# Transposing the two halves of the probabilities apart, and running the scores six tiles ahead instead of eight

## The chip, the cores and the metric

The kernel runs on one core of a Trainium2 chip. The metric is the device time of one execution in microseconds; three executions were timed, and their median counts. A core has five engines with a queue of instructions each, called here PE (TensorE, matrix products), DVE (VectorE), ACT (ScalarE), POOL (GpSimd) and SP (SyncE). They run beside each other and are ordered only by semaphores. SP computes nothing here: it issues DMAs, which 16 DMA engines carry out.

## What is computed

The input `x` is 4 sequences of 1024 tokens with 128 features. Four blocks follow each other: a 16-head attention whose heads are mixed before and after the softmax, a small feed-forward over 64 chosen tokens of each sequence, a second attention, and the feed-forward again. The change touches only the first attention:

```python
qkv = x @ Wqkv.T + bqkv                                    # x is layer-normed
q, k, v = split(qkv); q = apply_rope(q); k = apply_rope(k) # (b, 16 heads, 1024, 8)
logits = einsum('bhid,bhjd->bhij', q, k) * SCALE
logits = einsum('bhij,gh->bgij', logits, Wpre)             # mix of heads
attn = softmax(logits, axis=-1)
attn = einsum('bhij,gh->bgij', attn, Wpost)                # mix of heads
out = einsum('bhij,bhjd->bhid', attn, v)
x = x + out @ Wout.T + bout
```

Both mixes are taken out of the 1024 x 1024 matrices. For a mixed head g, the logits are one product over all 128 features of `q` scaled by a column of `Wpre`. The mix behind the softmax becomes a product of head g's probabilities with all of `v`, scaled by row values of `Wpost`, summed over the heads.

## The kernel before, in words

`attend_a` does this in 512 tiles: 4 sequences x 16 heads x 8 blocks of 128 queries. The text counts tiles by T and heads by G = T // 8. For one tile:

- PE computes 128 x 1024 scores, `scores(T)`: 6 matmuls of 512 columns (L311, L312, L315), since q and k are each split into a high and a low half-precision part. The scores go to one of three buffers in PSUM.
- DVE takes the negated row maximum (`row_max`, L410). ACT computes the exponentials (`exponentiate`, L361) into `probs`, and then their high half-precision part (`high`, L369) into `parts[:, T % 4, 0]`. DVE computes what is left, the low part (`low`, L416), into `parts[:, T % 4, 1]`.
- SP issues a DMA transpose (L292) that turns both parts, 128 x 2048 two-byte numbers (512 KB), into the ring `pT`.
- PE multiplies the turned parts by the two parts of scaled v, `times_v(T)`: 24 matmuls (L329, L331, L333). A column of ones gives the row sums.
- DVE inverts the row sums of two tiles at once (`invert`, L425). ACT scales the two outputs out of PSUM (`evict`, L378). POOL adds them to `acc` (`add`, L477).

Once for each head, ACT and DVE make the scaled high and low parts of q (L353, L401), and POOL makes the scaled v (`scale_v` L453, `high_v` L461, `low_v` L467). `low_v` consists of two instructions, and the second raises the semaphore `vlo_made`, for which PE waits ahead of `times_v` of the head's first tile.

The order on each engine is written out by hand. PE runs `scores(0)` to `scores(AHEAD_A - 1)`, and from then on `scores(T + AHEAD_A)` and `times_v(T)` by turns. DVE, ACT and POOL run a loop over i, in which the front work (maximum, exponentials, parts, scaled q, scaled v) is tied to i, and the back work (`invert`, `evict`, `add`) belongs to the pair of tiles that is `AHEAD_A` + 2 (for `add` `AHEAD_A` + 4 or 5) behind i. So with a smaller `AHEAD_A` each back step stands earlier against the tile that it works on, and in the same place against the front work.

The second attention also has DMA transposes on SP (L587, into `b_sent_pT`). They are of 128 x 256 two-byte numbers, 64 KB each.

Three rings tie the engines together. `high(T)` waits until the transpose of tile T - 4 has landed (`RING_P` = 4, through `wait_turned`). The transpose of T waits until `times_v(T - RING_T)` is done. `scores(T)` waits for the exponentials of T - 3. Also, `times_v(T)` of an even T waits until the pair of tiles T - 4 and T - 3 has been evicted.

Of the kernel before, what the change touches and what calls it, by code (L numbers as in the profile page):

```python
# [38 lines left out]
TURN_BANKS = 2  # L39
PSCALE = 2.0 ** 14  # L40
TILES_A = NB * HA * TPB
AHEAD_A, RING_T, RING_P = 8, 8, 4
GT_RING = 4
LN_EPS, RMS_EPS = 1e-5, 1e-6

# [207 lines left out]
def attend_a(st, qT, kh, kl, v, wpre, wpost, acc):  # L253
# [5 lines left out]
    with ExitStack() as s:  # L259
        probs = st.sb(s, "a_probs", [P, RING_P, SEQ])  # L260
        parts = st.sb(s, "a_parts", [P, RING_P, 2, SEQ], F16)
        pT = st.sb(s, "a_pT", [P, RING_T, 2, JB, P], F16)
# [13 lines left out]
        hi_ready, lo_ready = st.sem("a_hi_ready"), st.sem("a_lo_ready")  # L276
        turned = [st.sem(f"a_turned{i}") for i in range(RING_T)]
# [3 lines left out]

        def wait_turned(eng, T):

            eng.wait_ge(turned[T % RING_T], 16 * (T // RING_T + 1))

        @block.sync
        def _(sp):
            for T in range(TILES_A):
                if T >= RING_T:
                    sp.wait_ge(pv_done, T - RING_T + 1)  # L290
                sp.wait_ge(lo_ready, T + 1)
                sp.dma_start_transpose(pT[:, T % RING_T].rearrange("p a j q -> p (a j) q"),  # L292
                                       parts[:, T % RING_P].rearrange("p a c -> p (a c)")).then_inc(
                    turned[T % RING_T], 16)

        @block.tensor
        def _(pe):
# [20 lines left out]
            def times_v(T):  # L318

                G, t = T // TPB, T % TPB  # L320
                if t == 0:
                    pe.wait_ge(vlo_made, G + 1)
                if T >= 4 and T % 2 == 0:
                    pe.wait_ge(evicted, T - 2)
                wait_turned(pe, T)
                out = out_ps[:, T // 2 % 2, T % 2, :]
                for j in range(JB):
                    hi, lo = pT[:, T % RING_T, 0, j, :], pT[:, T % RING_T, 1, j, :]
                    pe.matmul(out[:, 0:D + 1], hi, vs[:, G % 2, 0, j, 0:D + 1], start=j == 0, stop=False,  # L329
                              skip_group_check=True)  # L330
                    pe.matmul(out[:, 0:D], hi, vs[:, G % 2, 1, j, 0:D], start=False, stop=False,  # L331
                              skip_group_check=True)
                    last = pe.matmul(out[:, 0:D + 1], lo, vs[:, G % 2, 0, j, 0:D + 1], start=False,  # L333
                                     stop=j == JB - 1, skip_group_check=True)
                last.then_inc(pv_done, 1)
# [9 lines left out]
        def _(act):  # L345
# [18 lines left out]
            def high(T):  # L364

                act.wait_ge(exp_done, T + 1)
                if T >= RING_P:
                    wait_turned(act, T - RING_P)
                act.activation(parts[:, T % RING_P, 0, :], probs[:, T % RING_P, :], ACT.Copy,  # L369
                               scale=PSCALE).then_inc(hi_ready, 1)  # L370
# [1268 lines left out]
```

## Time and profile before

| | |
|---|---|
| median of 3 runs | 2519.22 us (2517.87 to 2522.26) |
| time of the profiled execution | 2519.22 us |
| span of its instructions | 2517.4 us |
| PE busy | 2198.9 us, 87% of the span |
| DVE busy | 2116.7 us, 84% |
| ACT busy | 1817.7 us, 72% |
| POOL busy | 1239.9 us, 49% |
| DMA share, queue of SP | 73.0% of 16 engines' span |

The loop over the 512 tiles takes the span from about 78 to 1505 us, more than half of the whole. Busy shares over the whole span mix this loop with other stages, so they don't tell what bounds it. A row of a timeline gives start, duration, engine, line, what is written and read, how many instructions, and in brackets how long the engine stood idle before it and what released it. Ends of matmuls are modelled: one matmul overlaps the next, and what counts is the distance of their starts.

### The profile page before, as it was taken

What the parts mean: (1) busy time and instruction counts of PE and PEld (TensorE: products, weight loads), DVE (VectorE), ACT (ScalarE), POOL (GpSimd) and SP (SyncE); (2) the same over time, 40 slices, a digit from 0 to 9 for tenths busy, and PEclk for the clock granted to TensorE, in tenths of its full rate; (3) what the DMA queues carried; (4) which work ended last, traced back from release to release, by engine and by line L of the source; (5) the groups of instructions that cost most, each with busy time, mean ns of one, the idle gap of its engine ahead of it and who ended that gap; (6) DMA issues with size and microseconds to landing.
All of it is one profiled execution on the core that took longest, in us unless ns stands there. A gap on an engine that the chain in (4) does not pass through costs nothing. (4 is left out here: it accounts for less than half of the span.)

```text
span 2517.4 us, 62298 instructions
## 1 busy us (share of the span) xinstructions
PE 2198.9 (87%) x22572; PEld 1502.4 (60%) x22572; DVE 2116.7 (84%) x3170; ACT 1817.7 (72%) x2658; POOL 1239.9 (49%) x1482
## 2 busy tenths in 40 slices
PE   5899999999999999999999983556899999999464
PEld 3466667666667666667666663442455555555444
DVE  6899999999999999999999967755899999996674
ACT  1788888888888888888888860115899999996011
POOL 3444444444444444444444443200888888885120
PEclk9999999999999999999999996659899999999766
DMA  2799999999999999999999990006232222221001
GB/s 91 123 192 193 192 186 193 192 192 190 190 192 193 188 192 193 187 193 191 193 190 188 193 172 24 0 8 218 61 72 70 69 71 70 69 69 40 24 1 34
DMA packets 1183690, 333.53 MB, mean 132 GB/s; under 512 B 1145968, under 2 KB 1174512, under 8 KB 1183216
## 3 DMA queue, kind: packets, MB, share of 16 engines
q1 hardware_dynamic: 1182320, 326.97, 73.0%
q10 hardware_dynamic: 1152, 3.62, 0.4%
q8 instruction: 142, 2.33, 0.4%
q14 instruction: 76, 0.62, 0.1%
HBM read 30.57 MB, written 14.68 MB: 18 GB/s over the span
## 5 line engine op out<-in xcount | busy, mean ns | idle before, releaser
L329 PE MATMUL a_out_ps<-a_vs,a_pT 128*128 128x129 f16 x4096 | 726.0, 221 | 48.2 <-ACT a_own_out L378 46.7
L416 DVE SCALAR_TENSOR_TENSOR a_parts<-a_probs,a_parts 128x1024 f16<-128x1024 f32 x512 | 653.2, 1276 | 115.5 <-ACT a_parts L369 115.5
L333 PE MATMUL a_out_ps<-a_vs,a_pT 128*128 128x129 f16 x4096 | 724.4, 219 | 0.0
L331 PE MATMUL a_out_ps<-a_vs,a_pT 128*128 128x128 f16 x4096 | 724.3, 218 | 0.0
L361 ACT ACTIVATE a_probs<-a_score_ps,a_negmax 128x1024 f32<-128x1024 f32 x512 | 572.1, 1117 | 164.9 <-DVE a_negmax L410 164.9
L410 DVE TENSOR_REDUCE a_negmax<-a_score_ps 128x1 f32<-128x1024 f32 x512 | 621.3, 1213 | 2.5 <-PE a_score_ps L315 2.4
L369 ACT ACTIVATE a_parts<-a_probs 128x1024 f16<-128x1024 f32 x512 | 543.4, 1061 | 0.6 <-DMA a_pT<-a_parts 0.6
L329 PEld LDWEIGHTS a_out_ps<-a_vs,a_pT 128*128 128x128 f16 x4096 | 396.5, 97 | 146.1 <-ACT a_own_out L378 99.7
L331 PEld LDWEIGHTS a_out_ps<-a_vs,a_pT 128*128 128x128 f16 x4096 | 403.0, 98 | 44.6
L477 POOL TENSOR_TENSOR acc<-acc,a_own_out 128x256 f32<-128x256 f32 x256 | 248.3, 970 | 351.9 <-DVE a_parts L416 346.5
L311 PE MATMUL a_score_ps<-kh,a_qs 128*128 128x512 f16 x1024 | 388.6, 379 | 10.3 <-DVE a_qs L401 7.0
L333 PEld LDWEIGHTS a_out_ps<-a_vs,a_pT 128*128 128x128 f16 x4096 | 393.8, 96 | 0.0
L831 POOL TENSOR_SCALAR b_probs<-b_probs,b_rden 128x1024 f32<-128x1024 f32 x256 | 288.0, 1125 | 213.4 <-DVE b_rden L761 211.8
L312 PE MATMUL a_score_ps<-kl,a_qs 128*128 128x512 f16 x1024 | 388.9, 380 | 0.0
L755 DVE TENSOR_REDUCE b_negmax<-b_score_ps 128x1 f32<-128x1024 f32 x256 | 312.1, 1220 | 35.6 <-PE b_score_ps L633 31.8
L315 PE MATMUL a_score_ps<-kh,a_qs 128*128 128x512 f16 x1024 | 305.0, 379 | 0.0
L467 POOL TENSOR_TENSOR a_vs<-a_vtmp,a_vs 128x512 f16<-128x512 f32 x128 | 204.0, 1594 | 201.1 <-DVE a_parts L416 130.3
L722 ACT ACTIVATE b_probs<-b_score_ps,b_negmax 128x1024 f32<-128x1024 f32 x256 | 286.4, 1119 | 12.7 <-DVE b_negmax L755 11.3
L646 PE MATMUL b_turn_ps<-b_ident,b_probs 128*128 128x128 f32 x1792 | 282.2, 280 | 0.2
L646 PEld LDWEIGHTS b_turn_ps<-b_ident,b_probs 128*128 128x128 f32 x1792 | 203.9, 141 | 96.5 <-issue 40.7
L453 POOL TENSOR_TENSOR a_vtmp<-v,wpost 128x512 f32<-128x512 f32 x128 | 162.9, 1273 | 195.2 <-DVE a_parts L416 195.1
L733 ACT COPY b_pT<-b_turn_ps 128x512 f32<-128x512 f32 x320 | 186.8, 584 | 38.5 <-PE b_turn_ps L646 38.4
(200 smaller groups left out, 2737.0 us busy)
## 6 DMA issues: line engine op xcount, KB each, us to landing
a_pT<-a_parts SPq DMA_TRANSPOSE x512, 4.9
b_qs<-q_parts SPq DMA_DIRECT2D x128, 64.0 KB, 2.0
b_ks<-k_parts SPq DMA_DIRECT2D x128, 64.0 KB, 1.8
q_parts<-b_parts SPq DMA_DIRECT2D x32, 128.0 KB, 1.9
k_parts<-b_parts SPq DMA_DIRECT2D x32, 128.0 KB, 1.9
v_parts<-b_v_all SPq DMA_DIRECT2D x4, 1024.0 KB, 4.6
b_vs<-v_parts SPq DMA_DIRECT2D x32, 128.0 KB, 2.0
b_sent_pT<-b_sent_parts SPq DMA_TRANSPOSE x256, 2.3
```

Source lines behind the costliest of these rows:

```text
L311: pe.matmul(to, qhi, kh[:, kc], start=True, stop=False)
L312: pe.matmul(to, qhi, kl[:, kc], start=False, stop=False)
L315: last = pe.matmul(to, qlo, kh[:, kc], start=False, stop=True)
L329: pe.matmul(out[:, 0:D + 1], hi, vs[:, G % 2, 0, j, 0:D + 1], start=j == 0, stop=False, skip_group_check=True)
L331: pe.matmul(out[:, 0:D], hi, vs[:, G % 2, 1, j, 0:D], start=False, stop=False, skip_group_check=True)
L333: last = pe.matmul(out[:, 0:D + 1], lo, vs[:, G % 2, 0, j, 0:D + 1], start=False, stop=j == JB - 1, skip_group_check=True)
L361: act.activation(probs[:, T % RING_P, :], score_ps[T % 3][:], ACT.Exp, bias=negmax[:, T % 8:T % 8 + 1]).then_inc(exp_done, 1)
L369: act.activation(parts[:, T % RING_P, 0, :], probs[:, T % RING_P, :], ACT.Copy, scale=PSCALE).then_inc(hi_ready, 1)
L410: dve.tensor_reduce(negmax[:, T % 8:T % 8 + 1], score_ps[T % 3][:], AX.X, ALU.max, negate=True).then_inc(max_ready, 1)
L416: dve.scalar_tensor_tensor(out=parts[:, T % RING_P, 1, :], in0=probs[:, T % RING_P, :], scalar=PSCALE, in1=parts[:, T % RING_P, 0, :], op0 ...
L646: last = pe.transpose(turn_ps[m % TURN_BANKS][:, k * P:(k + 1) * P], probs[:, TILES * u + k, ORDER[jb] * P:(ORDER[jb] + 1) * P], ident[:])
L755: dve.tensor_reduce(negmax[:, t:t + 1], score_ps[t % 2][:], AX.X, ALU.max, negate=True).then_inc(max_ready, 1)
```

## The change

`AHEAD_A` and `RING_T` go from 8 to 6. The one transpose of a tile becomes two, of 128 x 1024 numbers (256 KB) each: the one of the high part waits for `hi_ready` (ACT's L369), the one of the low part for `lo_ready` (DVE's L416). Both raise the same semaphore of the tile's slot by 16, so that `wait_turned` now waits for 32 more in each turn of the ring. `RING_P` stays 4.

```diff
-AHEAD_A, RING_T, RING_P = 8, 8, 4
+AHEAD_A, RING_T, RING_P = 6, 6, 4
...
         def wait_turned(eng, T):
-            eng.wait_ge(turned[T % RING_T], 16 * (T // RING_T + 1))
+            eng.wait_ge(turned[T % RING_T], 32 * (T // RING_T + 1))
...
             for T in range(TILES_A):
                 if T >= RING_T:
                     sp.wait_ge(pv_done, T - RING_T + 1)
-                sp.wait_ge(lo_ready, T + 1)
-                sp.dma_start_transpose(pT[:, T % RING_T].rearrange("p a j q -> p (a j) q"),
-                                       parts[:, T % RING_P].rearrange("p a c -> p (a c)")).then_inc(
-                    turned[T % RING_T], 16)
+                for part, ready in ((0, hi_ready), (1, lo_ready)):
+                    sp.wait_ge(ready, T + 1)
+                    sp.dma_start_transpose(pT[:, T % RING_T, part], parts[:, T % RING_P, part, :]).then_inc(
+                        turned[T % RING_T], 16)
```

On SP, in the loop over the tiles, 512 transposes become 1024. The names in brackets are the semaphores waited for.

```order
-L292 DMA_TRANSPOSE a_pT<-a_parts 128x16x128 [waits a_lo_ready] x8
-L292 DMA_TRANSPOSE a_pT<-a_parts 128x16x128 [waits a_lo_ready,a_pv_done] x504
+L293 DMA_TRANSPOSE a_pT<-a_parts 128x8x128 [waits a_hi_ready]
+L293 DMA_TRANSPOSE a_pT<-a_parts 128x8x128 [waits a_lo_ready]
+L293 DMA_TRANSPOSE a_pT<-a_parts 128x8x128 [waits a_hi_ready]
+L293 DMA_TRANSPOSE a_pT<-a_parts 128x8x128 [waits a_lo_ready]
```

A transpose of half the blocks stands behind each of the two waits, in the order high, low, high, low.

On PE, where a head's first `times_v` begins (here head 1, tile 8). `a_qlo_made` marks the first scores of a head, `a_vlo_made` the first `times_v` of one. Before:

```order
L311 MATMUL a_score_ps<-kh,a_qs 128x512 [waits a_exp_done,a_qlo_made]
L312 MATMUL a_score_ps<-kl,a_qs 128x512
L311 MATMUL a_score_ps<-kh,a_qs 128x512
L312 MATMUL a_score_ps<-kl,a_qs 128x512
L315 MATMUL a_score_ps<-kh,a_qs 128x512 x2
L329 MATMUL a_out_ps<-a_vs,a_pT 128x129 [waits a_turned0,a_evicted,a_vlo_made]
L331 MATMUL a_out_ps<-a_vs,a_pT 128x128
```

The same place in the changed kernel, again head 1, tile 8:

```order
L311 MATMUL a_score_ps<-kh,a_qs 128x512 [waits a_exp_done]
L312 MATMUL a_score_ps<-kl,a_qs 128x512
L311 MATMUL a_score_ps<-kh,a_qs 128x512
L312 MATMUL a_score_ps<-kl,a_qs 128x512
L315 MATMUL a_score_ps<-kh,a_qs 128x512 x2
L329 MATMUL a_out_ps<-a_vs,a_pT 128x129 [waits a_turned2,a_evicted,a_vlo_made]
L331 MATMUL a_out_ps<-a_vs,a_pT 128x128
```

Before, the wait for the scaled v comes behind the first scores of the head after it. Now it comes two tiles earlier, behind `scores(14)`.

On ACT, at the start of the loop, the changed kernel's rows (+) against those before (-). L378 is `evict`, L353 the scaled q.

```order
-L369 ACTIVATE a_parts<-a_probs 128x1024 [waits a_turned3,a_exp_done]
-L361 ACTIVATE a_probs<-a_score_ps,a_negmax 128x1024 [waits a_lo_ready,a_max_ready]
-L369 ACTIVATE a_parts<-a_probs 128x1024 [waits a_turned4,a_exp_done]
-L353 ACTIVATE a_qs<-qT,wpre 128x1024 [waits a_scored]
-L361 ACTIVATE a_probs<-a_score_ps,a_negmax 128x1024 [waits a_lo_ready,a_max_ready]
 L378 ACTIVATE a_own_out<-a_out_ps,a_rden 128x128 [waits a_rden_ready]
 L378 ACTIVATE a_own_out<-a_out_ps,a_rden 128x128
-L369 ACTIVATE a_parts<-a_probs 128x1024 [waits a_turned5,a_exp_done]
-L361 ACTIVATE a_probs<-a_score_ps,a_negmax 128x1024 [waits a_lo_ready,a_max_ready]
-L369 ACTIVATE a_parts<-a_probs 128x1024 [waits a_turned6,a_exp_done]
+L369 ACTIVATE a_parts<-a_probs 128x1024 [waits a_turned3,a_exp_done]
```

The first `evict` comes two exponentials earlier. From there on the order repeats as before, with each `evict` behind the exponentials of an even tile.

## Rows read from the trace of the kernel before

**Rows 1.** busy time by engine in three stretches: the loop over the tiles, one head, 2.4 us.

```profile
core 0: us, PE busy (x) PEld busy (x) DVE busy (x) ACT busy (x) POOL busy (x), PEclk, DMA share, GB/s
84.40:1504.60 1420.20, 1369.12 (x15330) 985.79 (x15328) 1297.89 (x1339) 1226.01 (x1592) 671.47 (x573) 1.00 1.14 191
911.95:934.13 22.18, 21.48 (x244) 15.45 (x242) 20.40 (x22) 19.25 (x26) 10.58 (x10) 1.00 1.16 191
935.10:937.50 2.40, 2.40 (x29) 1.69 (x27) 2.09 (x3) 2.40 (x5) 0.00 (x0) 1.00 1.14 208
```

**Rows 2.** the page's costliest groups: line, engine, count, busy, mean ns, idle before, releaser.

```profile
L416 DVE SCALAR_TENSOR_TENSOR a_parts<-a_probs,a_parts 128x1024 f16<-128x1024 f32 x512 | 653.2, 1276 | 115.5 <-ACT a_parts L369 115.5
...
L361 ACT ACTIVATE a_probs<-a_score_ps,a_negmax 128x1024 f32<-128x1024 f32 x512 | 572.1, 1117 | 164.9 <-DVE a_negmax L410 164.9
L410 DVE TENSOR_REDUCE a_negmax<-a_score_ps 128x1 f32<-128x1024 f32 x512 | 621.3, 1213 | 2.5 <-PE a_score_ps L315 2.4
L369 ACT ACTIVATE a_parts<-a_probs 128x1024 f16<-128x1024 f32 x512 | 543.4, 1061 | 0.6 <-DMA a_pT<-a_parts 0.6
```

**Rows 3.** PE's timeline: start, duration, line, idle before it.

```profile
931.32 0.23 PE L329 MATMUL a_out_ps<-a_vs,a_pT 128*128 128x129 f16 x1 [0.70 <-ACT a_own_out L378]
...
936.65 0.22 PE L329 MATMUL a_out_ps<-a_vs,a_pT 128*128 128x129 f16 x1
...
944.20 0.59 PE L315 MATMUL a_score_ps<-kh,a_qs 128*128 128x512 f16 x2
944.63 0.22 PE L329 MATMUL a_out_ps<-a_vs,a_pT 128*128 128x129 f16 x1
```

**Rows 4.** POOL's timeline, the second low_v of heads 38 and 39.

```profile
931.29 1.12 POOL L467 TENSOR_TENSOR a_vs<-a_vtmp,a_vs 128x512 f16<-128x512 f32 x1 [1.16 <-ACT a_own_out L378]
...
953.46 1.12 POOL L467 TENSOR_TENSOR a_vs<-a_vtmp,a_vs 128x512 f16<-128x512 f32 x1 [1.16 <-ACT a_own_out L378]
```

**Rows 5.** ACT's timeline in the same head.

```profile
930.64 0.62 ACT L378 ACTIVATE a_own_out<-a_out_ps,a_rden 128x128 f32<-128x128 f32 x2
...
938.12 1.07 ACT L369 ACTIVATE a_parts<-a_probs 128x1024 f16<-128x1024 f32 x1
```

**Rows 6.** DVE's timeline in the same head and the next.

```profile
929.59 1.62 DVE L416 SCALAR_TENSOR_TENSOR a_parts<-a_probs,a_parts 128x1024 f16<-128x1024 f32 x1
...
944.63 1.31 DVE L416 SCALAR_TENSOR_TENSOR a_parts<-a_probs,a_parts 128x1024 f16<-128x1024 f32 x1
945.86 1.21 DVE L410 TENSOR_REDUCE a_negmax<-a_score_ps 128x1 f32<-128x1024 f32 x1
948.22 1.23 DVE L416 SCALAR_TENSOR_TENSOR a_parts<-a_probs,a_parts 128x1024 f16<-128x1024 f32 x1 [1.15 <-ACT a_parts L369]
```

**Rows 7.** the tile a_pT: its DMA transposes (issue ns min/median/max) and their landing.

```profile
L292 SPq DMA_TRANSPOSE a_pT<-a_parts x512: 1315/2457/4213, 84.5 to 1498.5; - x171
...
DMA to landing us min/median/max: 4.3/4.9/7.5
```

**Rows 8.** the tile b_sent_pT, in the second attention: its transposes and their landing.

```profile
L587 SPq DMA_TRANSPOSE b_sent_pT<-b_sent_parts x256: 1167/1168/2097, 1768.5 to 2306.9; - x128
...
DMA to landing us min/median/max: 2.3/2.3/4.4
```

**Rows 9.** SP's timeline: two transposes of the first attention, two of the second.

```profile
925.66 2.20 SPq L292 DMA_TRANSPOSE a_pT<-a_parts  x1
...
927.96 2.23 SPq L292 DMA_TRANSPOSE a_pT<-a_parts  x1
...
1800.49 2.46 SPq L587 DMA_TRANSPOSE b_sent_pT<-b_sent_parts  x2
```

**Rows 10.** DVE's and SP's timelines at the end of the loop.

```profile
1495.25 1.22 DVE L416 SCALAR_TENSOR_TENSOR a_parts<-a_probs,a_parts 128x1024 f16<-128x1024 f32 x1 [0.56 <-ACT a_parts L369]
...
1504.56 0.17 DVE L425 RECIPROCAL a_rden<-a_out_ps 128x2 f32<-128x2 f32 x1 [3.39 <-PE a_out_ps L333]
...
1498.53 3.03 SPq L292 DMA_TRANSPOSE a_pT<-a_parts  x1
```

## The prediction

> **What bounds the kernel now.** I read the busy times in stretches first. The loop over the 512 tiles takes 1420.2 us of the span, and one head (8 tiles) takes 22.18 us of it, 2.77 us a tile; in that head PE is busy for 21.48 us, DVE for 20.40, ACT for 19.25 [rows 1]. PE looks like the bound, and it isn't quite. Its tiles follow each other at 2.66 us (three in 7.98 us, from 936.65 to 944.63), so 8 of them need 21.3 us; the other 0.9 us is one stop for each head, released by ACT's `evict` [rows 3]. The groups with their waits tell who sets the pace: DVE hardly ever waits for PE's scores (2.5 us in 512 tiles), but 115.5 us for ACT's `high`, and ACT waits 164.9 us for DVE's maximum [rows 2]. So DVE and ACT, each waiting for the other's next step, run at 22.18 us a head, and PE keeps up with 0.9 us to spare. The landing of transposes stops ACT for 0.6 us in all [rows 2].
>
> The transposes are closer to a limit than these waits say. SP's issue of one takes 2.46 us in the median, 1.32 at least and 4.21 at most, and it lands 4.9 us after its issue began [rows 7]. Two issues in a row are 0.10 us apart (925.66 + 2.20 to 927.96) [rows 9]. As the same instruction can be issued in 1.32 us, the rest must be SP held up while the DMA engines still work on the one before. While they stream they move 208 GB/s, over a whole head 191 [rows 1]: they are busy for 92% of the time.
>
> **What moves with the front work and what doesn't.** Two separate things change in the order: `times_v` and its companions come two tiles earlier against the front work, and transposes go out in halves. In DVE's, ACT's and POOL's loops the back step stands where one stood before, only for the next pair, since 6 and 8 are both even. Their instructions, durations and waits for each other stay, and with them 22.18 us a head: 0 us, as long as PE and the transposes keep up. That has to be shown for three waits.
>
> *The scaled v.* `vlo_made` now has to be there behind `scores(8G + 6)`, not `scores(8G + 8)`. In the head shown, that is where PE stopped for `evict` until 931.32 [rows 3]. POOL's second `low_v`, tied to the front work, ends at 931.29 + 1.12 = 932.41 [rows 4], ACT's `evict` at 931.26 [rows 5]. So PE's stop gets a new releaser and ends 1.1 us later. Behind it PE needs 21.3 us for 8 tiles, and reaches the next such place at about 953.7; there the v is ready at 953.46 + 1.12 = 954.58 [rows 4]. PE stops for 0.9 us again, and keeps the 22.17 us between the two. The question is who waits for the later PE. DVE's shortest distance behind PE in this head is at the maximum that starts at 945.86, for scores that ended at 944.20 + 0.59 = 944.79 [rows 3, 6]: 1.07 us. With PE 1.1 us late it starts some 0.1 us late. Behind it DVE stands idle for 1.15 us before its `low` at 948.22 [rows 6], which takes that up. Value taken: 0, with 0.1 us a head, 6 us in all, as the dear end and nothing to gain.
>
> *The two rings of the transposes.* A low part is ready at 929.59 + 1.62 = 931.21 [rows 6]. Its slot in `parts` is wanted again by the `high` of four tiles later, at 938.12 [rows 5], 6.9 us on; before, the landing took 4.9 us from the issue, or up to 7.5 [rows 7]. PE now wants it where tile 304 began, at 936.65 [rows 3], plus the 1.1 us: 6.5 us on. A whole transpose behind a busy SP would at times be too late for six tiles of lead. A half is shorter. No half of this size is in the trace. A 64 KB transpose lands after 2.3 us [rows 8], a 512 KB one after 4.3 at least [rows 7]; by size between them, 256 KB takes 2.3 + 2.0 x 192 / 448 = 3.2 us. With 1.3 us of queue (below) that is 4.5 us, under both 6.5 and 6.9. Cost 0; the ends are 2.3 and 4.3 us, and even the latter gives 5.6.
>
> *SP's issues.* This is the term that decides. Twice as many go through SP's queue. The 64 KB transposes cost 1.17 us each, as do nearly all 256 of them [rows 8], and follow each other 1.29 us apart (2.46 - 1.17) [rows 9]; the 512 KB one costs 1.32 us at least. So an issue has a large part that size does not touch. By size between both, a half costs 1.17 + 0.15 x 192 / 448 = 1.23 us, and 1.33 with the 0.10 us between issues. That is 16 x 1.33 = 21.3 us a head, under 22.18. The ends are 1.27 us (20.3 a head) and, with 1.32 + 0.10, 1.42 us (22.7 a head); SP becomes the bound from 22.18 / 16 = 1.386 us on. I take 1.33, as the small steps of size seen are small too. Tiles don't come evenly: from the low part ready at 931.21 to the one at 944.63 + 1.31 = 945.94 six come in 14.7 us [rows 6], for which SP needs 16.0. So up to 1.3 us of queue builds up, and the slower tiles around each head's scaled q clear it. While it lasts the high parts start no earlier than SP comes to them, so the early start of the high part is worth less than it seems. The DMA engines have the same bytes to move; at 208 GB/s 512 KB take 2.52 us of a tile's 2.77.
>
> Here the row and a rule of the Trainium skill point different ways. By the 4.9 us to land against 2.77 us a tile, the fixed part of one transpose already runs beside the data of another. The Trainium skill, "DMA: Bandwidth & Descriptors", section "Rules for kernel authors", says that many small transfers should be coalesced into one large transfer; its section "Anatomy of one DMA" puts about 2.0 us of fixed time on a DMA from POOL's path. If that were paid in series for each added DMA, the loop would grow by some 1000 us as an estimate from that page. The trace's overlap excludes it, and what is left of the rule is SP's 1.23 us.
>
> **The ends of the loop.** At the start the six or eight tiles run at DVE's and ACT's pace anyway, so 0. At the end the last low part is ready at 1495.25 + 1.22 = 1496.47, but SP begins its transpose at 1498.53, as it is still busy with the one before; PE's last sums are there at 1504.56 [rows 10]. Between this issue and 1504.56 lie the landing, at least 4.3 us, and the last tile's matmuls. In halves, walking SP's queue forward at 1.33 us an issue, the last half is issued at about the same 1498.5, but it lands after 3.2 us and not 4.3. That ends the loop 1.1 us earlier (ends: 0, and 1.1 + 2.1 = 3.2 if SP has no queue left by then). What comes after is untouched.
>
> **Sum.** 0 for 62 heads, 0 at the start, -1.1 at the end: span 2517.4 - 1.1 = 2516.3 us, and with the 1.8 us that lie around the span 2518.1 us. The profiled execution's own time is the median of the three, so nothing is to be shifted.
>
> **The rivals.**
>
> *SP becomes the bound (slower).* Mechanism: fixed time of an issue, in SP's queue, from 1.386 us a half on. For it: the spare is 0.05 us in each of 16 issues a head, the one unblocked 512 KB issue plus the gap is 1.42, issues are held up now for reasons that I only inferred, and hold-ups would come on top. Against it: a 64 KB issue costs 1.17. At 1.42 a head takes 22.7 us: (22.7 - 22.18) x 63 = +33 us, 2551 us. If hold-ups add another 0.1 us to each half, a head takes 24.3 us: +134 us, 2652 us.
>
> *The wait for v is added in full (slower).* If something that I overlooked ties the front work to PE's later position, each head pays 1.1 us: 64 x 1.1 = +70 us, 2588 us. Against it: the spans of 1.07 and 1.15 us above. It decides once DVE's waits for scores exceed its idle time in front of `low`.
>
> *The front work gets faster (faster).* DVE's `low` took from 1.22 to 1.62 us in one head [rows 6]. If a smoother stream of transposes disturbs DVE and ACT less, 0.2 us a head would give -13 us, 2505 us. Against it: the same bytes are moved, and the long ones stand where POOL computes too.
>
> *The change gains nothing because high parts aren't sent early.* Then the tail's 1.1 us go as well: 2519.2 us, within the forecast's own range.
>
> **How the numbers follow.** Forecast 0.56 (own range 2514 to 2523, with the 6 us of the late maximum at its end); SP as the bound 0.33, of which 0.24 up to 2558 us and 0.09 beyond it; the wait for v 0.04; faster 0.07. The range for 8 in 10 reaches from 2514 to 2558: 0.56, plus 0.24, plus a little of the faster case. A change of 0.2% (5 us) is about what a measurement of this kernel tells from none. So faster 0.07, within 0.56, slower 0.37.
>
> **What the profile afterwards would show.** PE's idle time before L329 is released by POOL's `a_vs` instead of ACT's `evict`, still 0.9 us a head, and a head takes 22.18 us. Transposes: 1024, issue about 1.23 us in the median, landing about 3.2. ACT's wait for a transpose stays under 2 us in all, and PE waits for none. The last sums come about 1.1 us earlier. If instead SP's issues stand back to back, 1.39 us apart or more, and ACT or PE wait for `a_pT`, SP is the bound. If DVE's wait for scores rises from 2.5 us to tens, it is the wait for v.

## The result and the profile after

The changed kernel takes 2605.3 us (median of 4 runs, 2600.7 to 2606.8), the kernel before, run beside it, 2520.05 us: the ratio is 1.0338, with a 95% interval from 1.0325 to 1.0351. The change makes it 85 us slower. The prediction was 2518.1 us with a range from 2514 to 2558; the result lies outside it.

The page of the changed kernel, its first lines and the groups that answer to [rows 2]:

```profile
span 2598.6 us, 62812 instructions
...
PE 2213.3 (85%) x22572; PEld 1502.9 (58%) x22572; DVE 2153.1 (83%) x3170; ACT 1837.0 (71%) x2658; POOL 1179.2 (45%) x1482
...
L329 PE MATMUL a_out_ps<-a_vs,a_pT 128*128 128x129 f16 x4096 | 727.3, 222 | 116.6 <-DMA a_pT<-a_parts 113.5
...
L416 DVE SCALAR_TENSOR_TENSOR a_parts<-a_probs,a_parts 128x1024 f16<-128x1024 f32 x512 | 663.8, 1296 | 70.2 <-ACT a_parts L369 69.2
L410 DVE TENSOR_REDUCE a_negmax<-a_score_ps 128x1 f32<-128x1024 f32 x512 | 624.5, 1220 | 89.7 <-PE a_score_ps L315 87.2
L361 ACT ACTIVATE a_probs<-a_score_ps,a_negmax 128x1024 f32<-128x1024 f32 x512 | 568.7, 1111 | 179.1 <-DVE a_negmax L410 171.0
L369 ACT ACTIVATE a_parts<-a_probs 128x1024 f16<-128x1024 f32 x512 | 540.8, 1056 | 69.1 <-DMA a_pT<-a_parts 66.6
```

From the page of the kernel before, PE's group beside it:

```profile
L329 PE MATMUL a_out_ps<-a_vs,a_pT 128*128 128x129 f16 x4096 | 726.0, 221 | 48.2 <-ACT a_own_out L378 46.7
```

DVE still does the same work, but its waits have changed hands. `low` waits less for ACT (69.2 us, before 115.5), the maximum now waits 87.2 us for PE's scores (before 2.4), ACT's `high` waits 66.6 us for a transpose to land (before 0.6), and PE itself waits 113.5 us for transposes (before, it stopped for ACT's `evict`, 46.7 us). The new waits lead to one thing, `a_pT`: PE and ACT wait for it themselves, and DVE waits behind PE. The loop is no longer paced by DVE and ACT; it is paced by the transposes.

The stretch from 200 to 1400 us of the changed kernel, with the columns of [rows 1], then the transposes with the columns of [rows 7]:

```profile
core 0: us, PE busy (x) PEld busy (x) DVE busy (x) ACT busy (x) POOL busy (x), PEclk, DMA share, GB/s
200.00:1400.00 1200.00, 1113.38 (x12343) 793.23 (x12342) 1078.41 (x1080) 1004.21 (x1286) 496.83 (x463) 1.00 1.11 181
...
L293 SPq DMA_TRANSPOSE a_pT<-a_parts x1024: 1231/1331/3164, 85.1 to 1581.9; - x171
...
DMA to landing us min/median/max: 3.2/3.4/5.8
```

181 GB/s were moved, before 191: the transposes of 512 tiles simply take longer. The landing of a half takes 3.2 us at least and 3.4 in the median, near the forecast of about 3.2. An issue takes 1.23 us at least, but 1.23 was forecast for the median, which is 1.33.

The last sums of the loop, the row that answers to 1504.56 in [rows 10]:

```profile
1586.88 0.17 DVE L425 RECIPROCAL a_rden<-a_out_ps 128x2 f32<-128x2 f32 x1 [5.35 <-PE a_out_ps L333]
```

1586.88 - 1504.56 = 82.3 us, and the span grew by 2598.6 - 2517.4 = 81.2 us. So the loss arises in the loop, 0.16 us a tile; behind it 1.1 us are given back.

SP's timeline of the changed kernel, one transpose in a row, in a quiet piece and around a slow one; high and low parts by turns:

```profile
975.32 1.26 SPq L293 DMA_TRANSPOSE a_pT<-a_parts  x1
...
976.63 1.34 SPq L293 DMA_TRANSPOSE a_pT<-a_parts  x1
...
978.07 1.28 SPq L293 DMA_TRANSPOSE a_pT<-a_parts  x1
...
982.23 2.12 SPq L293 DMA_TRANSPOSE a_pT<-a_parts  x1
...
984.45 1.28 SPq L293 DMA_TRANSPOSE a_pT<-a_parts  x1
```

From 975.32 to 976.63 a high part, from 976.63 to 978.07 a low part: 1.31 and 1.44 us, 2.75 a tile, with 0.04 and 0.10 us between issues. Over the loop 98% of the issues stand back to back like this, and a pair takes 2.92 us in the mean (1.37 + 1.55, from the starts of all issues). 2.76 of it is the quiet pair, just under the 2.77 us of a tile before; 0.16 are issues like the one at 982.23, which took 2.12 us. What happened there shows in the busy times of short stretches (columns as above; the last is GB/s):

```profile
980.80:982.10 1.30, 1.30 (x23) 1.18 (x20) 1.30 (x2) 1.30 (x2) 0.59 (x1) 1.00 1.03 191
982.40:983.40 1.00, 0.84 (x4) 0.20 (x2) 1.00 (x3) 0.81 (x1) 0.00 (x0) 1.00 2.13 61
983.40:984.40 1.00, 0.17 (x3) 0.18 (x4) 1.00 (x2) 0.96 (x4) 0.00 (x0) 1.00 0.49 105
984.60:985.60 1.00, 1.00 (x21) 1.00 (x19) 0.54 (x2) 1.00 (x2) 0.00 (x0) 1.00 1.16 229
```

At 982.40 the transposes fall from 191 to 61 GB/s for a microsecond, and then catch up at 229. The same happens in the kernel before:

```profile
923.80:924.80 1.00, 1.00 (x9) 0.51 (x7) 1.00 (x1) 0.61 (x3) 1.00 (x2) 1.00 2.49 124
924.90:925.90 1.00, 1.00 (x16) 0.78 (x15) 0.00 (x0) 1.00 (x2) 0.46 (x1) 1.00 0.23 43
926.00:927.00 1.00, 1.00 (x15) 0.76 (x13) 0.95 (x1) 1.00 (x3) 0.00 (x0) 1.00 1.27 290
```

These stops recur every 12 us or so. In the packets of the trace each begins within about 0.5 us of a 16 KB packet on the queue of instructions (q8), a fetch of instructions. From 200 to 1400 us of the changed kernel there are 97 such fetches, all 97 beside a stop, and all 85 of SP's issues that took over 1.6 us lie beside a fetch. Of the 411 pairs of a high and a low part in this stretch, those with no fetch during them or up to 1 us ahead take 2.76 us in the mean, the 100 others 3.41 us. In the kernel before, too, a stop lies beside each of its 102 fetches in this stretch.

### The profile page after: what moved, and what is told of

Its sections match the earlier page's. It is cut to its first block and busy times, and to the rows that moved or that the text cites. A ratio compares the mean times of both kernels' runs of the same rounds, so it can differ in the third digit from the quotient of the medians.

```text
span 2598.6 us, 62812 instructions
## 1 busy us (share of the span) xinstructions
PE 2213.3 (85%) x22572; PEld 1502.9 (58%) x22572; DVE 2153.1 (83%) x3170; ACT 1837.0 (71%) x2658; POOL 1179.2 (45%) x1482
## 5 line engine op out<-in xcount | busy, mean ns | idle before, releaser
L329 PE MATMUL a_out_ps<-a_vs,a_pT 128*128 128x129 f16 x4096 | 727.3, 222 | 116.6 <-DMA a_pT<-a_parts 113.5
L331 PE MATMUL a_out_ps<-a_vs,a_pT 128*128 128x128 f16 x4096 | 725.9, 218 | 0.0
L416 DVE SCALAR_TENSOR_TENSOR a_parts<-a_probs,a_parts 128x1024 f16<-128x1024 f32 x512 | 663.8, 1296 | 70.2 <-ACT a_parts L369 69.2
L410 DVE TENSOR_REDUCE a_negmax<-a_score_ps 128x1 f32<-128x1024 f32 x512 | 624.5, 1220 | 89.7 <-PE a_score_ps L315 87.2
L369 ACT ACTIVATE a_parts<-a_probs 128x1024 f16<-128x1024 f32 x512 | 540.8, 1056 | 69.1 <-DMA a_pT<-a_parts 66.6
L331 PEld LDWEIGHTS a_out_ps<-a_vs,a_pT 128*128 128x128 f16 x4096 | 403.4, 98 | 39.7 <-issue 0.3
L477 POOL TENSOR_TENSOR acc<-acc,a_own_out 128x256 f32<-128x256 f32 x256 | 187.0, 731 | 377.9 <-DVE a_parts L416 369.1
```

What stands on the lines that cost most here:

```text
L410: dve.tensor_reduce(negmax[:, T % 8:T % 8 + 1], score_ps[T % 3][:], AX.X, ALU.max, negate=True).then_inc(max_ready, 1)
L416: dve.scalar_tensor_tensor(out=parts[:, T % RING_P, 1, :], in0=probs[:, T % RING_P, :], scalar=PSCALE, in1=parts[:, T % RING_P, 0, :], op0 ...
```

## The experiments

**The lead and the halves apart.** First the halves with the old lead (`AHEAD_A, RING_T, RING_P = 8, 8, 4` in the changed kernel):

> The transposes in halves, with the lead and the ring at 8 as before. Theory A (SP's queue is full: in the changed kernel two halves cost SP 1.32 + 1.44 = 2.76 us a tile when nothing holds them, and hold-ups add 0.16, so 2.92): the lead plays no part, 2595 to 2610 us, issues back to back. Theory B (the transposes land too late for six tiles of lead): with eight tiles of lead PE no longer waits for them, 2515 to 2530 us.

Measured: 2616.4 us, ratio 1.0393 (1.037 to 1.0415). Theory B falls. With eight tiles of lead it is even a little slower than with six. Why is not shown. Then the lead alone (`6, 6, 4` in the kernel before):

> One transpose a tile as before, lead and ring at 6. Theory A: SP has the same queue as before, so the loop keeps about 22.18 us a head; whole transposes land up to 7.5 us after their issue, so PE waits for a few of them: 2518 to 2530 us. Theory B (the short lead costs): 2580 us or more. Either way PE's stop for each head is released by POOL's scaled v instead of ACT's evict.

Measured: 2519.9 us, ratio 0.9998 (0.9988 to 1.0007). The shorter lead costs nothing, and this run shows the prediction's part on the scaled v as it was worked out. Its group of PE from 200 to 1400 us, and DVE's maximum:

```profile
L329 PE MATMUL a_out_ps<-a_vs,a_pT 128*128 128x129 f16 x3464 | 613.8, 221 | 37.5 <-POOL a_vs L467 35.6 <-DMA a_pT<-a_parts 1.9
...
L410 DVE TENSOR_REDUCE a_negmax<-a_score_ps 128x1 f32<-128x1024 f32 x434 | 527.3, 1215 | 3.3 <-PE a_score_ps L315 0.7
```

PE's stop of each head has changed hands, from ACT's `evict` to POOL's scaled v, and has not grown (37.5 us in this stretch, before 38.2). DVE's waits for scores are as short as before. So all of the loss comes from the halves.

**Fewer bytes, as many issues.** In the changed kernel the low part's transpose took four blocks instead of eight. The other four blocks are left out, and PE reads the first four twice:

```diff
+                    nb = JB - 4 * part
-                    sp.dma_start_transpose(pT[:, T % RING_T, part], parts[:, T % RING_P, part, :]).then_inc(
+                    sp.dma_start_transpose(pT[:, T % RING_T, part, 0:nb], parts[:, T % RING_P, part, 0:nb * P]).then_inc(
```

> The changed kernel, but only the first four of the eight blocks of the low part are transposed, and PE reads these four twice: 1024 issues as in the changed kernel, 3/4 of the bytes. Theory A1 (an issue's own time fills SP's queue, and the DMA engines' pauses only hold it up when they are full): unheld pairs stay near 2.7 us, a little under the 2.77 that DVE and ACT need, hold-ups nearly vanish: 2518 to 2535 us. Theory A2 (each DMA instruction takes about 1.4 us whatever its size and what the DMA engines do): no change, 2600 us.

Measured: 2578.8 us, ratio 1.0228 (1.0211 to 1.0245), between both. Busy times from 200 to 1400 us, then three issues (a low one, a high one, and a low one beside a fetch):

```profile
200.00:1400.00 1200.00, 1126.67 (x12507) 804.35 (x12505) 1091.53 (x1094) 1015.81 (x1301) 505.40 (x469) 1.00 0.84 138
...
670.31 1.28 SPq L294 DMA_TRANSPOSE a_pT<-a_parts  x1
...
671.69 1.25 SPq L294 DMA_TRANSPOSE a_pT<-a_parts  x1
...
675.67 1.77 SPq L294 DMA_TRANSPOSE a_pT<-a_parts  x1
```

The quiet pair now costs 2.68 us in the median (1.25 + 0.04 and 1.28 + 0.10, rounded), near what the prediction had said of SP (2.66). So in the changed kernel, where it is 2.76, something other than SP's own time added the last 0.08: the data. But hold-ups had not vanished, against theory A1: the mean pair took 2.88 us, 0.20 more, though the DMA engines moved only 138 GB/s. The low part's issue at 675.67 took 1.77 us with a single transpose of eight blocks ahead of it. Even in quiet pieces the low part's issue ends where the data of the high part end, 9 ns before them in the median, and only the high part's issue, which ends 0.57 us behind the data ahead of it, is SP's own time. So SP's queue, in part still held by data, is a bound at 2.88 us a tile, slower than DVE and ACT.

**One tiny transpose more.** In the kernel before, behind each tile's transpose:

```diff
+                sp.dma_start_transpose(extra[:, T % RING_P, :], parts[:, T % RING_P, 0, 0:P]).then_inc(
+                    turned[T % RING_T], 16)
```

> The kernel before, with one more transpose behind each tile's, of a single 128 x 128 block into a tile that nothing reads: 1024 issues, 17/16 of the bytes, lead and ring 8. Theory A1: SP pays at least 1.17 + 0.07 us more a tile. A whole transpose takes 1.32 us unheld, so 2.66 a tile unheld, but the hold-ups of the whole ones (2.46 in the median) no longer have room: 2.9 to 3.2 us a tile, 2590 to 2740 us. If what costs in the changed kernel were the data in halves and not the number of issues: 2.77 x 17/16 at most by the DMA engines' share of 92%, 2520 to 2535 us.

Measured: 3007.1 us, ratio 1.193 (1.191 to 1.195). One sixteenth more bytes costs 487 us, 0.95 us a tile, and more than the dear end of the expectation. SP's timeline (tiny, whole, tiny), and busy times of three stretches (the last three columns are PEclk, DMA share and GB/s):

```profile
853.55 1.72 SPq L296 DMA_TRANSPOSE a_extra<-a_parts  x1
...
855.37 1.34 SPq L293 DMA_TRANSPOSE a_pT<-a_parts  x1
...
856.76 1.97 SPq L296 DMA_TRANSPOSE a_extra<-a_parts  x1
...
853.00:855.30 2.30, 1.55 (x15) 1.55 (x16) 1.16 (x2) 2.30 (x5) 0.53 (x1) 0.50 1.15 214
855.70:856.50 0.80, 0.80 (x9) 0.77 (x8) 0.80 (x2) 0.04 (x1) 0.52 (x1) 0.50 0.02 0
856.70:859.00 2.30, 2.30 (x8) 0.88 (x7) 2.30 (x4) 1.55 (x2) 2.06 (x2) 0.50 1.15 214
```

The issue of the tiny one, begun at 853.55, ends 1.72 us later at 855.27; the last packets of the whole one ahead of it end at 855.35. The next whole one is issued at 855.37, and its first packets come at 856.57, 1.2 us later. The tiny one's own data are through at 855.58, and from then on nothing moves for 1.0 us: 0 GB/s. So SP's issue stands at most one transpose ahead of the data. When that place is taken by a tiny one, its data cover only 0.2 of the 1.2 us from the start of an issue to its first packet. A tile takes some 2.5 us of data plus 1.2, and with the hold-ups 3.72 in the mean. The granted clock of PE is 0.50 in the stretches shown and 0.93 from 200 to 1400 us; it does not set the pace, since 99% of SP's issues stand back to back.

**Three small ones**, with half of the bytes. Half of the blocks are left out, and PE reads the others twice:

```diff
-                for part, ready in ((0, hi_ready), (1, lo_ready)):
+                for part, ready, b0, b1 in ((0, hi_ready, 0, 4), (1, lo_ready, 0, 2), (1, lo_ready, 2, 4)):
```

> The changed kernel with three transposes a tile and half the bytes: four blocks of the high part, and twice two blocks of the low part; PE reads each block more than once, the rest is left out. Streaming would take about 1.4 us a tile. Each issue still takes SP 1.17 us at least, plus 0.05 to 0.10 between them: 3 x 1.3 = 3.9 us a tile, 3.9 - 2.77 = 1.13 us more in each of 512 tiles, 3050 to 3150 us. If bytes alone decided: 2520 us.

Measured, in one execution only: 3188.8 us, a little over the expectation. From 200 to 1400 us:

```profile
200.00:1400.00 1200.00, 846.28 (x8842) 562.00 (x8840) 774.64 (x773) 722.36 (x921) 352.79 (x331) 0.99 0.33 66
```

The mean distances of SP's starts are 1.26, 1.30 and 1.52 us, 4.08 a tile, with 66 GB/s moved. Each issue ends 0.5 to 0.8 us after the data ahead of it have streamed out, in the median. So the number of issues bounds here, not the bytes; most of the fetches' hold-ups fall into the third distance.

**Half of the tiles in halves.**

```diff
+                if T % 2 == 1:
+                    sp.wait_ge(lo_ready, T + 1)
+                    sp.dma_start_transpose(...)        # whole, as before
+                    continue
                 for part, ready in ((0, hi_ready), (1, lo_ready)):
```

> Lead and ring 6; tiles with even T in halves, odd ones whole: 1.5 transposes a tile, the same bytes. Theory S (streaming: the DMA engines take 1.36 us for a half and 2.50 us for a whole one, each transpose waits for the one before to stream out, and fetches of instructions stop all of it for a while every 11.7 us): 2.61 us a tile of streaming instead of 2.72 in the changed kernel, plus 0.2 us of stops, 2.81 us a tile, 2535 to 2555 us. Theory I (the time of an issue alone fills SP's queue): an unheld whole one and a pair take 1.42 + 2.68 = 4.1 us for two tiles, far under 5.5, so 2517 to 2523 us.

Measured: 2546.7 us, ratio 1.0098 (1.0082 to 1.0115), as theory S has it: 2.82 us a tile. An issue's own time can't be the bound here, as 4.1 us of it are needed for two tiles and 5.65 were taken. What bounds is the streaming. By the packets, from the first packet of one to the first of the next and away from fetches, the data of a half take 1.37 us in the median (in the changed kernel) and of a whole one about 2.5: two halves 2.74. For two tiles of this kernel that is 5.25 us, and the stops by fetches, 0.2 us a tile, come on top.

**Fewer instructions on PE.** The stops were laid to PE's fetches, since PE runs 60 matmuls and weight loads a tile. Left out of the changed kernel: the 8 matmuls at L331 with their weight loads.

> The changed kernel without the 8 matmuls of each tile at L331 (the low part of v is left out), so that PE runs 44 and not 60 instructions a tile. The transposes are untouched. Theory F (the stops of the transposes come from PE's instruction fetches, one of 16 KB each 4.25 tiles): one fetch each 5.8 tiles, hold-ups fall from 0.16 to about 0.12 us a tile, -20 us: 2578 to 2592 us. If the stops had another cause (time or bytes moved) and PE doesn't bound: 2600 to 2610 us. Below 2560 us, PE's own work would have been part of the bound.

Measured: 2583.2 us, ratio 1.025 (1.0233 to 1.0267), -22 us. The queue of instructions on the page of the changed kernel, with packets, MB and share:

```profile
q8 instruction: 142, 2.33, 0.4%
```

And on the page of this kernel:

```profile
q8 instruction: 110, 1.80, 0.3%
```

8192 instructions fewer, 32 fetches fewer: one of 16 KB for 256 instructions. They now come 16.6 us apart instead of 12.3. The mean distance of SP's starts from one high part to the next falls from 2.926 to 2.891 us, and 0.035 x 512 = 18 us. The median distances stay at 1.32 and 1.44 us, so the quiet pieces are as before, and only the stops have become fewer. So PE's instruction stream slows the transposes. That PE had less to do had no part in it: it waited still more for transposes (201.6 us against 85.6 in the same stretch).

**What set the pace before.** In ACT's loop of the kernel before, `evict` behind `high`:

```diff
-                if i >= AH + 2 and i % 2 == 0:
-                    evict((i - AH - 2) // 2)
                 if 1 <= i <= TILES_A:
                     high(i - 1)
+                if i >= AH + 2 and i % 2 == 0:
+                    evict((i - AH - 2) // 2)
```

> The kernel before, with ACT's evict behind and not ahead of high in each turn of its loop. It tests what set the pace before: if DVE and ACT waiting for each other did (DVE's low waits 115 us in all for high, which stood behind evict), DVE's waits of 0.31 us vanish, and a head takes 21.6 to 22.0 us instead of 22.18: 2485 to 2512 us. Under that, streaming (2.5 us a tile plus 0.2 of stops, 21.6 us a head) and PE (21.3) bound. If the transposes' streaming was the bound already: no change, 2518 to 2522 us.

Measured: 2490.1 us, ratio 0.9878 (0.9862 to 0.9895): 30 us faster than the kernel before. From its page:

```profile
L416 DVE SCALAR_TENSOR_TENSOR a_parts<-a_probs,a_parts 128x1024 f16<-128x1024 f32 x512 | 664.5, 1298 | 56.1 <-ACT a_parts L369 54.9
L361 ACT ACTIVATE a_probs<-a_score_ps,a_negmax 128x1024 f32<-128x1024 f32 x512 | 571.4, 1116 | 100.9 <-DVE a_negmax L410 97.1
...
L369 ACT ACTIVATE a_parts<-a_probs 128x1024 f16<-128x1024 f32 x512 | 540.2, 1055 | 60.4 <-DMA a_pT<-a_parts 59.8
```

DVE's wait for `high` falls from 115.5 us [rows 2] to 56.1 and ACT's for the maximum from 164.9 to 100.9. So this pair did set the pace. What comes next is ACT's wait for transposes, 60.4 us where 0.6 had been: a tile now takes 2.71 us, and 98% of SP's issues stand back to back (71% in the kernel before). So whole transposes bound the loop at about 2.70 us a tile, 0.07 under the pace of the kernel before. That is how near they were when each was given 0.22 us more. The same edit in the changed kernel:

> The changed kernel with evict behind high, the edit that took 30 us off the kernel before. Theory S (in the changed kernel the transposes' streaming, 2.92 us a tile, is the bound, and DVE and ACT are not): the edit is worth nothing there, 2595 to 2612 us. If DVE's and ACT's waits for each other still had a part in the changed kernel's pace: 2570 to 2590 us.

Measured: 2606.8 us, ratio 1.0353 (1.0337 to 1.0369): worth nothing where the halves bound. Two variants of the faster kernel:

> Whole transposes, lead and ring 6, evict behind high. Alone, the shorter lead changed nothing (2519.9 us). Now that the loop runs at the pace of the transposes (2.71 us a tile) and they are queued, two tiles less of lead may cost: 2490 us if the lead still plays no part, 2495 to 2510 us if PE now waits for some transposes.

Measured: 2492.6 us, 0.9896 (0.9881 to 0.9911), against 2490.1 with eight tiles of lead: the same within the intervals. Then six buffers of parts, also with six tiles of lead:

> The same with six buffers of parts instead of four (RING_P 6). ACT's waits for a landed transpose (51 us of 1200 with evict behind high) vanish, but if streaming (2.50 us a tile and some 0.2 of stops by fetches) is the floor they only move to another wait: 2485 to 2492 us. If those waits were latency and not throughput: 2465 to 2480 us.

Measured: 2494.9 us, 0.9901 (0.9886 to 0.9916). More buffers gain nothing. ACT's waits for transposes are gone from the trace, and PE waits for them instead (12.0 us from 200 to 1400 us), so they were throughput and not latency.

**The other way: one transpose for two tiles.**

```diff
-AHEAD_A, RING_T, RING_P = 8, 8, 4
+AHEAD_A, RING_T, RING_P = 8, 8, 6
...
-            for T in range(TILES_A):
+            for T in range(0, TILES_A, 2):
...
-                sp.wait_ge(lo_ready, T + 1)
-                sp.dma_start_transpose(pT[:, T % RING_T].rearrange("p a j q -> p (a j) q"),
-                                       parts[:, T % RING_P].rearrange("p a c -> p (a c)")).then_inc(
-                    turned[T % RING_T], 16)
+                sp.wait_ge(lo_ready, T + 2)
+                sp.dma_start_transpose(pT[:, t0:t0 + 2].rearrange("p r a j q -> p (r a j) q"),
+                                       parts[:, p0:p0 + 2].rearrange("p r a c -> p (r a c)")).then_inc(
+                    turned[t0 // 2], 16)
```

> Lead and ring 8, RING_P 6, evict behind high, and one transpose of 1 MB for each two tiles. Theory S: with some 0.22 us of fixed time in each transpose (two halves stream in 2.72 us, a whole one in 2.50), a tile streams in about 2.39 us, and the stops by fetches are made up for faster; streaming is no longer the bound, and PE (21.3 us a head) and DVE (21.3) are: 21.4 to 21.7 us a head, 2465 to 2485 us. If the size of a transpose didn't matter beyond the halves: 2488 to 2495 us.

Measured: 2466.7 us, ratio 0.9798 (0.9784 to 0.9811), 52 us faster than the kernel before, 139 us faster than the changed one and 23 us faster than `whole_evict_after`, which has the same order on ACT. `RING_P` is 6 here; more buffers gained nothing in `evict_after_p6`. From 200 to 1400 us:

```profile
200.00:1400.00 1200.00, 1200.00 (x13539) 880.70 (x13538) 1165.83 (x1185) 1085.54 (x1412) 541.84 (x507) 1.00 1.16 199
```

PE is busy without a break, 1200.00 of 1200.00 us: now it is the bound, at 2.66 us a tile. But not all of the expectation came true. Away from fetches a pair's data take 5.05 us from first to last packet in the median, twice the 2.50 of a whole one in `whole_evict_after`, so beyond 512 KB the fixed time is no longer seen. What the pair saves is in the stops: the mean over all lies 0.18 us above that for a pair of tiles, where single wholes lie 0.20 above it for each tile. Why a longer transpose loses less by a stop was not tried.

## Why the prediction was wrong, step by step

*What bounds the kernel before* was right: DVE and ACT in each other's way, with PE 0.9 us a head behind. `whole_evict_after` shows it.

*The front work and the wait for the scaled v* were right: 0 us, and the same stop from another releaser, by `whole_lead6`. The rival that it is added in full has fallen.

*The rings and the lead* were right in substance: six tiles of lead cost nothing while transposes keep up. The half's landing, 3.2 us at least and 3.4 in the median, came out near the interpolated 3.2.

*SP's issues* were nearly right in size as long as nothing holds them: 1.23 us at least against 1.23, and 2.68 us for the quiet pair of `split_lo_half` against 2.66. But 16 x 1.33 = 21.3 us a head took them as never held; in the changed kernel the mean issue came 1.46 us behind the one before, 23.4 us a head. What held them is the next step.

*"The DMA engines have the same bytes to move"* is the step that failed. It took 208 GB/s from whole transposes as a rate that would hold for halves. The data of a half take 1.37 us and not 2.52 / 2 = 1.26, and SP's quiet issues, which end with them, come 2.76 us a tile apart instead of 2.52. The spare on that path was not 8% but about 0.07 us a tile. The reason was in the rows: from 1.32 to 4.21 us for one issue [rows 7] says that SP was being held. The prediction inferred as much, and did not put it into its sum.

*The hold-ups* were named as a rival's worse case ("hold-ups would come on top") and not priced from the trace. They are 0.16 us a tile, and the slices of 1 us above show them in the kernel before as well. There they cost next to nothing (ACT waited 0.6 us for transposes in all): a whole transpose streamed in about 2.5 us, and the rest of the 2.77 was there to catch up. In halves no such rest is left. The sum that holds is 2.76 + 0.16 = 2.92 us a tile. Unrounded, the distance of starts rose from 2.767 to 2.926 us, and 0.159 x 512 = 81 us.

The rival "SP becomes the bound" has the right signs (back to back, over 1.39 us apart, ACT and PE waiting for `a_pT`) and a price of 33 to 134 us that holds the 85. It had a chance of 0.33, and its mechanism is only half of it: SP's issues bound by themselves in `three_small`, at 4.08 us a tile, and nearly so in `split_lo_half`, at 2.88, but in the changed kernel it was the data that bound, at 2.92.

*The end of the loop* was right where it stood alone. From the start of the last issue to the last sums it is 5.0 us (1581.9 to 1586.88) instead of 6.0 (1498.53 to 1504.56), about the 1.1 us less of the forecast. But that last issue came 83 us later.

As for the coalescing rule of the Trainium skill ("DMA: Bandwidth & Descriptors", section "Rules for kernel authors"), the prediction set it aside because landings overlap. The runs side with the rule, that many small transfers should be made one large one, though at another price than that of a fixed time paid in series for each: 512 KB in two pieces cost 85 us, one tiny piece more for each tile 487 us, and two tiles in one piece belong to the fastest kernel. What overlaps is one transpose with the one before it, not more.

## What to carry to other kernels

A queue whose issue times vary by a factor of three is being held by what it feeds. Its capacity is the mean time of an issue when issues stand back to back, and not the shortest one; compare that with the pace of the loop before splitting anything. To find out how near an off-path resource is, speed up what bounds: here the next bound was 0.07 us a tile away. And when two limits lie within 3% of each other, add the small stops (here instruction fetches) to both sums.

## What the hardware showed that I had not expected

- The issue of a transpose of 256 KB on SP ends when the transpose ahead of it has streamed out (0.01 to 0.02 us after its last packet, in the median); the issue of a tiny one ended 0.13 us before that, and that of a whole one 0.9 us after it, in the kernel before. At least 1.17 us pass from an issue's start to its first packet. So data flow without a gap only while one transpose lasts longer than about 1.2 us.
- The data of SBUF to SBUF transposes take 0.48 us for 64 KB and 0.78 for 128 KB where each runs alone (`three_small`, first to last packet), and 1.37 us for 256 KB, about 2.5 for 512 KB and 5.03 for 1 MB in a queue (from the first packet to that of the next, medians away from fetches).
- A fetch of 16 KB of instructions (256 of PE's) stops the transposes for about a microsecond, 43 to 124 GB/s in the slices shown instead of 191 to 208, and they then run at up to 290. The trace has a second queue of instructions (q14, packets of 8 KB, 47 in the same stretch of the changed kernel), and its packets cost little: pairs of issues beside one of them alone took 2.78 us in the mean, against 2.76 for pairs beside no fetch.
